# A layer norm chain, a planned start and a score product in 32-row strips, in one step, on eight cores

## The chip, the cores and the metric

The kernel runs on the 8 cores of one Trainium2 chip. Every core does two of the sixteen sequences and talks to no other core. The time is the device time of the slowest core in microseconds (us), taken as the median of several executions. The engines of a core are named as the profile names them: PE (TensorE matmul), PEld (TensorE weight load), DVE (VectorE), ACT (ScalarE), POOL (GpSimd), SP (SyncE, which starts the transfers).

## The reference, cut to what matters

```python
x = L0_attn_x                                   # (16, 256, 128)
x = x + 0.5 * ffn(layernorm(x), ...)            # shared weights in both halves
x = x + attention(layernorm(x), ...)
x = x + 0.5 * ffn(layernorm(x), ...)

def layernorm(x): return (x - mean) / sqrt(var + 1e-5)
def ffn(x):       # 8 experts of 128 x 256, the best two by softmax, and one shared expert
    y = sum(w[e] * (silu(x @ w_gate[e]) * (x @ w_up[e])) @ w_down[e]) + the shared expert
def attention(x): # 16 query heads, 4 key heads, head size 8, in two halves of 4
    a1, a2 = softmax(q1 k1'), softmax(q2 k2') applied to v1, v2, causal
    y = concat(a1 - lambda * a2, a1 + lambda * a2) @ Wo.T
```

## The kernel before

Each core runs six stages: the first feed-forward of its two sequences (`f` = 0, 1), attention of both (`b` = 0, 1), and the second feed-forward of both (`f` = 2, 3). A layer norm stands ahead of each, `norm(l)` for `l` = 0 to 5. In a feed-forward all nine experts are done for all 256 tokens: `gate_proj`, `up_proj` (six matmuls of 256 columns each, since a product is made of a high and a low part) and `down_proj`. `hidden` and `weigh` on DVE stand between, `spread` brings the token weights of the experts into rows.

The norm chain is `stats` and `moments` (DVE), `lifted` (DVE: minus the mean, and the variance plus epsilon), `power` (POOL: the root by a power, then the product with minus the mean), `normed` (ACT: two activations with scale and bias), `turn_x` (PE), `x_hi` (ACT), `x_lo` (DVE). After that PE can work on the sequence.

In attention a pass of four heads and both halves is made of `turn_q`, six units `scores` (first score product, whose maxima DVE takes in `score_max`), `turn_q2`, six units `mix` (second score product, keys as the standing side, less the row maximum), `exp` (ACT), `causal` (POOL), `values` (PE, four tiles of 32 columns side by side). Keys lie in `kb`, one 32-row strip per key head, with zeros in the other strips. Four of the six `mix` units multiply `kb` by the queries `q2` over all 128 rows.

The order on each engine is not written by hand. `plan()` walks through all steps with a duration for each (`PARTS`), the times at which data is expected (`LOADED`, `CLEARED`) and preferences (`AHEAD`, `PREFER`, `PATIENCE`), and gives a list per engine and a PSUM bank for each unit. The engines run these lists in order; only semaphores hold them. A time in `CLEARED` or `LOADED` orders the list and makes no engine wait.

At the start POOL makes constants: the identity, cleared tiles `qs`, `ks`, `v1`, `kb`, the ranks (`before`, `rank_bar`) and `pick`, the standing side of `spread`, whose matmuls use 16 rows of the array. PE does `WARM_UP[0]` matmuls of 512 columns on the identity before the first `turn_x`, and `WARM_UP[1]` after it. SP starts x of sequence 0, the small table, and the nine experts in turn.

Of the kernel before, what the change touches and what calls it, by code (L numbers as in the profile page):

```python
# [65 lines left out]
PREFER = {
    "add_att": 4.8, "add_y": 5.5, "all_odds": -1.7, "balance": -0.8, "below_one": 104, "best_two": 1.1,
    "causal": 8, "choose": -0.1, "clear_k": -21.7, "clear_q": -8.8, "clear_v": -31.1, "combine": -5.7,
    "compare": 1.3, "count": 5, "denominators": -11.5, "down_proj": -125.7, "exp": 7.7, "gate_max": 6.4,
    "gate_proj": -96.4, "gate_tanh": -1.2, "gated_v": -21.7, "guess": -34.8, "hidden": -42.8, "inverse": -16.4,  # L70
    "invert_two": 5.5, "keep_o": -0.4, "keep_qkv": -19.8, "keep_spread": 0.2, "keep_w": -8.3, "less_max": -50.1,
    "lifted": -0.8, "load_table": -6.5, "logits": 0.6, "lower": -0.4, "make_gain": -13.2, "make_ident": 19.4,
    "make_lambda": 20.1, "make_mask": -1.4, "make_ranks": 59.7, "make_rotary": 23.4, "mean_sq": 2.6, "mix": -4,
    "moments": 0.3, "newton": 1.8, "normalise": -23.7, "normed": -73.4, "odds": -0.7, "out_proj": 5.2,
    "place_k": -10.8, "place_q": 11.6, "place_q2": -0.4, "power": 6.8, "project": 0.2, "raise_two": 29.5,
    "rotate": 2, "row_max": -15.7, "scale_heads": 8.9, "score_max": -51.3, "scores": -5.1, "shift": -6.5,
    "shift_hi": -36.3, "silu": 14, "silu_mul": -42, "split_att_hi": 24.1, "split_att_lo": 4.4, "split_gate_hi":
    17, "split_gate_lo": 0.2, "split_hi": 9.7, "split_lo": -64.8, "spread": 5.3, "stack": 6, "stack_hi": -93,
    "stats": -2.3, "sum_two": 13.7, "times_lambda": 13.7, "turn_k": 2.4, "turn_o": -63.6, "turn_q": -155.5,
    "turn_q2": 0.1, "turn_w": 18.7, "turn_x": 8, "turn_y": 2.7, "turn_ya": 26.7, "up_proj": 3.9, "values": -1.1,  # L80
    "warm_up": 0.8, "weigh_v": -184.7, "weights": 2.5, "weights_hi": -29, "weights_lo": 26, "x_hi": 1.1, "x_lo":
    -7.5, "y_out": -4.9, "ya_hi": 16.5, "ya_lo": 2.5,
# [9 lines left out]
    "tensor": {"warm_up": "4.0", "turn_x": ".22", "logits": ".6", "turn_w": ".12", "spread": ".23", "gate_proj": ".69",  # L92
# [27 lines left out]
CLEARED = {"q": (0.6, 20.0), "v": (0.6, 60.0), "k": (20.0, 30.0), "mask": 50.0}  # L120
LOADED = {"x": 5.2, "small": 4.5, "expert": 6.4, "next": 1.75, "att": 21.5}


def plan():
# [25 lines left out]
    step(G, "make_ranks", at=4.0)  # L150
# [16 lines left out]
    def norm(l, after, at=0.0):  # L167
        step(V, "stats", l, after=after, at=at)
        step(V, "moments", l, after=[("stats", l)])
        step(V, "lifted", l, after=[("moments", l)])  # L170
        step(G, "power", l, after=[("lifted", l), ("make_ident",)])
        step(S, "normed", l, after=[("power", l), ("turn_x", l - 2) if l >= 2 else None])
        step(T, "turn_x", l, after=[("normed", l), ("make_ident",)])
        if l == 0:
            step(T, "warm_up", 1, after=[("turn_x", 0)])
        step(S, "x_hi", l, after=[("turn_x", l)])
        step(V, "x_lo", l, after=[("x_hi", l)], frees_bank=("turn_x", l))

    def gate(f, l):
# [14 lines left out]
        for q in range(E // 2):  # L194
            step(T, "spread", f, q, after=[("keep_w", f)])
# [201 lines left out]
def macaron(nc, x_in, small_in, experts, att_w, out):  # L397
# [4 lines left out]
    with ExitStack() as ctx:  # L402
# [35 lines left out]
        less_mean = sb("less_mean", [P, 2, SUB])  # L438
# [125 lines left out]
        def _(pool):  # L564
# [859 lines left out]
```

## Time and profile before

| | |
|---|---|
| median of 3 runs | 181.25 us (180.35 to 181.33) |
| the profiled execution, its own time | 180.73 us |
| its span on the slowest core (core 1) | 179.0 us |
| spans of the eight cores | 176.8 to 179.0 us |
| PE busy | 164.5 us, 92% of the span |
| DVE busy | 135.8 us, 76% |
| ACT busy, POOL busy | 94.3 us, 53.3 us |

The span runs from the first to the last instruction of a core; 1.7 us of the execution lie around it. Unless another core is named, rows are of core 1. A matmul's own length in the profile holds its latency, so the time that it takes of PE is read from one start to the next.

### The profile page before, as it was taken

How to read it: one execution, taken by the hardware profiler on the slowest of the kernel's cores; microseconds unless marked ns; L12 is line 12 of the kernel's file. 1: busy time of each engine (PE TensorE's matmuls, PEld its weight loads, DVE VectorE, ACT ScalarE, POOL GpSimd, SP SyncE). 2: the span in 40 equal slices, each digit the busy share in tenths (PEclk: the TensorE clock that was granted, in tenths of full speed). 3: DMA queues.
4: the chain of work that ended last, by engine and by line, in shares of the span. 5: the costliest groups of instructions: out<-in, count | busy, mean ns of one | idle time of the engine just before them, and what ended most of it. 6: DMA issues, size and time to landing. Idle time of an engine off the chain costs nothing.

```text
span 179.0 us, 3368 instructions; the slowest of 8 cores (176.8 to 179.0 us)
## 1 busy us (share of the span) xinstructions
PE 164.5 (92%) x1079; PEld 131.0 (73%) x1079; DVE 135.8 (76%) x427; ACT 94.3 (53%) x192; POOL 53.3 (30%) x123
## 2 busy tenths in 40 slices
PE   6429999999999988989998999999999999999992
PEld 5129898998999965445664577568768998999981
DVE  0464879864568996999996999866768989887870
ACT  3246456213942219578789667769845251362210
POOL 7979200000249202086450605725500100000000
PEclk9999999999999999999999999999999999999998
DMA  4996000000000000000000000000000000010001
GB/s 81 265 305 237 8 0 5 0 0 0 5 0 2 4 2 0 0 0 0 4 0 2 4 0 0 4 2 0 4 0 2 0 4 0 0 29 4 0 0 29
DMA packets 2688, 4.48 MB, mean 25 GB/s; under 512 B 368, under 2 KB 1520, under 8 KB 2672
## 3 DMA queue, kind: packets, MB, share of 16 engines
q1 hardware_dynamic: 2672, 4.27, 8.3%
q8 instruction: 9, 0.15, 0.4%
q14 instruction: 7, 0.06, 0.1%
HBM read 4.01 MB, written 0.26 MB: 24 GB/s over the span
## 4 chain that ended last, share of the span: by engine, by line
PE 50%; ACT 2%; DVE 1%; issue 1%; DVEq 0%; ACTq 0%
PE bank L1257 9%; PE bank L1188 6%; PE bank L1190 5%; PE bank L1189 5%; PE bank L1328 4%; PE bank L1317 4%; PE bank L1343 4%; PE bank L1316 3%; PE bank L1331 2%; PE bank L1357 2%; PE bank L1347 2%; PE bank L1225 1%; ACT kb L769 1%; PE bank L1292 1%; ACT q L777 1%
## 5 line engine op out<-in xcount | busy, mean ns | idle before, releaser
L1188 PE MATMUL bank<-x_hi,w_hi 128*128 128x256 f32 x144 | 47.9, 332 | 0.4 <-ACT act_g L746 0.4
L1189 PE MATMUL bank<-x_hi,w_lo 128*128 128x256 f32 x144 | 41.0, 285 | 0.0
L1190 PE MATMUL bank<-x_lo,w_hi 128*128 128x256 f32 x144 | 41.0, 284 | 0.0
L1257 PE MATMUL bank<-hid,w_raw 128*128 128x256 f32 x144 | 36.7, 380 | 0.2 <-DVE hid L998 0.2
L1092 DVE TENSOR_REDUCE mx<-bank 128x4 f32<-128x512 f32 x48 | 31.0, 683 | 4.3 <-PE bank L1317 4.0
L989 DVE TENSOR_TENSOR hid<-act_g,bank 128x512 f32<-128x512 f32 x36 | 24.6, 683 | 11.1 <-PE bank L1190 8.8
L684 POOL TENSOR_SCALAR_AFFINE_SELECT probs<-probs 128x256 f32<-128x256 f32 (+1 forms) x48 | 22.9, 486 | 26.4 <-ACT probs L794 25.2
L1188 PEld LDWEIGHTS bank<-x_hi,w_hi 128*128 128x128 f32 x144 | 28.0, 194 | 3.6 <-issue 1.3
L1189 PEld LDWEIGHTS bank<-x_hi,w_lo 128*128 128x128 f32 x144 | 28.1, 195 | 0.7
L1190 PEld LDWEIGHTS bank<-x_lo,w_hi 128*128 128x128 f32 x144 | 27.9, 194 | 0.0
L794 ACT ACTIVATE probs<-bank 128x512 f32<-128x512 f32 x48 | 26.4, 604 | 1.9 <-PE bank L1331 1.0
L1257 PEld LDWEIGHTS bank<-hid,w_raw 128*128 128x128 f32 x144 | 24.7, 189 | 3.1 <-DVE hid L998 0.6
L1317 PE MATMUL bank<-kb,q 128*128 128x512 f32 x48 | 23.4, 525 | 0.0
L998 DVE TENSOR_TENSOR hid<-hid,w_all 128x512 f32<-128x512 f32 x32 | 21.9, 686 | 0.6
L744 ACT ACTIVATE act_g<-bank 128x512 f32<-128x512 f32 x18 | 10.8, 602 | 19.0 <-PE bank L1190 18.9
L746 ACT ACTIVATE act_g<-bank 128x512 f32<-128x512 f32 x18 | 10.8, 597 | 18.5 <-PE bank L1190 13.2
L642 POOL TENSOR_TENSOR rstd<-rstd,minus_half 128x2 f32<-128x2 f32 x6 | 4.2, 701 | 50.1 <-DVE rstd L879 50.1
L980 DVE SCALAR_TENSOR_TENSOR act_g<-act_g,bank 128x512 f32<-128x512 f32 x18 | 12.3, 685 | 4.6 <-ACT act_g L744 4.4
L1316 PE MATMUL bank<-mask_b,ident_b 128*128 128x512 bf16 x32 | 12.3, 385 | 1.3 <-ACT kb L769 0.5
L1328 PE MATMUL bank<-q,kb 128*128 128x512 f32 x32 | 12.4, 430 | 0.4 <-ACT q L785 0.3
L1317 PEld LDWEIGHTS bank<-kb,q 128*128 128x128 f32 x48 | 9.3, 193 | 1.3 <-issue 1.1
L735 ACT COPY w_all<-bank 128x512 f32<-128x512 f32 x16 | 8.5, 595 | 3.2 <-PE bank L1225 3.2
(153 smaller groups left out, 251.6 us busy)
## 6 DMA issues: line engine op xcount, KB each, us to landing
w_raw<-in_experts_dram SPq DMA_DIRECT2D x9, 384.0 KB, 9.4
x_sb<-in_x_dram SPq DMA_DIRECT2D x2, 128.0 KB, 4.1
out_dram<-x_sb SPq DMA_DIRECT2D x2, 128.0 KB, 1.9
wa_raw<-in_att_w_dram SPq DMA_DIRECT2D x1, 176.0 KB, 10.1
small<-in_small_dram SPq DMA_DIRECT2D x1, 28.0 KB, 3.1
```

Of the source, the lines that this page charges most:

```text
L684: g.affine_select(out=v, in_=v, compare_op=ALU.is_ge, fill=0.0, base=0, pattern=pat, channel_multiplier=-1).then_inc(causal_done, 1)
L794: read_bank(s.activation(probs[:, hp % 2, j, :], ps_of("mix", b, u)[:], ACT.Exp, scale=float(HALF) ** -0.5), "mix", b, u)
L989: v.tensor_tensor(hid[:, c % 3, :], act_g[:, c % 2, :], u_ps[:], ALU.mult).then_inc(hid_done, 1)
L998: v.tensor_tensor(hv, hv, wv, ALU.mult).then_inc(weighed_dve, 1)
L1092: read_bank(v.tensor_reduce(mx[:, b, c, half, rep, :], ps_of("scores", b, u)[:].rearrange("p (r k) -> p r k", r=KVH), AX.X, ALU.max), "sco ...
L1188: t_.matmul(o, a_hi, m_hi, start=start, stop=False)
L1189: t_.matmul(o, a_lo, m_hi, start=False, stop=False)
L1190: return t_.matmul(o, a_hi, m_lo, start=False, stop=stop)
L1257: ins = t_.matmul(y_ps[:, 0:SEQ], w_raw[:, e, 2, k], hid[:, c % 3, m], start=n == 0 and h == 0, stop=n == NE - 1 and h == 1)
L1316: t_.matmul(o, ident_b[:], mask_b[:], start=True, stop=False)
L1317: t_.matmul(o, q1[:, half, rep, qt * P:(qt + 1) * P], kb[:, b, half, :, kt * P:(kt + 1) * P], start=not diagonal, stop=True).then_inc(unit ...
L1328: ins = t_.matmul(o[:], kb[:, b, half, j, 0:P], q2[:, half, i0:i0 + 2, :], start=True, stop=True)
```

## The change

The norm chain loses `lifted` and the product with minus the mean. POOL now adds epsilon to the variance and takes the root; `normed` moves from ACT to DVE, as two subtract-and-multiply instructions. `make_ranks` gives `pick` away to a step of its own, `make_pick`. The first warm-up has 13 matmuls and the second 2. Four of six `mix` units read only the 32 rows of their key head, from keys and from queries. All numbers of the planner are new, so the order on every engine is, too.

```diff
-WARM_UP = (10, 5)
-PATIENCE = 0.09
+WARM_UP = (13, 2)
+WARM_MATMUL = 0.215
+PATIENCE = 0.04
...
-AHEAD = (-308.7, -464.8, -40.9, -35.1, -24.5, -43.8)
+AHEAD = (-1142.4, -1297.3, -17.5, -10.6, 4, 1367.5)
...
-CLEARED = {"q": (0.6, 20.0), "v": (0.6, 60.0), "k": (20.0, 30.0), "mask": 50.0}
-LOADED = {"x": 5.2, "small": 4.5, "expert": 6.4, "next": 1.75, "att": 21.5}
+CLEARED = {"q": (9.0, 20.0), "v": (0.6, 60.0), "k": (20.0, 30.0), "mask": 50.0}
+LOADED = {"x": 5.0, "small": 4.7, "expert": 6.95, "next": 1.5, "att": 21.5}
...
-                self_.done(g.tensor_tensor(rstd[:, p], rstd[:, p], minus_half[:], ALU.pow))
-                g.tensor_tensor(less_mean[:, p], less_mean[:, p], rstd[:, p], ALU.mult).then_inc(rstd_done, 1)
+                self_.done(g.tensor_scalar(rstd[:, p], mv[:, p, :, 1], LN_EPS, None, ALU.add))
+                g.tensor_tensor(rstd[:, p], rstd[:, p], minus_half[:], ALU.pow).then_inc(rstd_done, 1)
...
-                for j in range(SUB):
-                    ins = s.activation(xn[:, p, j, :], x_sb[:, b, j, :], ACT.Identity, bias=less_mean[:, p, j:j + 1],
-                                       scale=rstd[:, p, j:j + 1])
-                ins.then_inc(xn_done, 1)
...
-                v.tensor_scalar(less_mean[:, p], mv[:, p, :, 0], -1.0, None, ALU.mult)
-                v.tensor_scalar(rstd[:, p], mv[:, p, :, 1], LN_EPS, None, ALU.add).then_inc(stats_done, 1)
+                ins.then_inc(stats_done, 1)
+
+            def normed(l):
+
+                p, b = l % 2, l % BATCH
+                dve.wait_ge(rstd_done, l + 1)
+                if l >= 2:
+                    dve.wait_ge(xT_done, l - 1)
+                for j in range(SUB):
+                    ins = v.tensor_scalar(xn[:, p, j, :], x_sb[:, b, j, :], mv[:, p, j, 0:1], rstd[:, p, j:j + 1],
+                                          ALU.subtract, ALU.mult)
+                ins.then_inc(xn_done, 1)
...
-                    ins = t_.matmul(o[:], kb[:, b, half, j, 0:P], q2[:, half, i0:i0 + 2, :], start=True, stop=True)
+                    strip = slice(GRP * j, GRP * j + GRP)
+                    ins = t_.matmul(o[:], kb[strip, b, half, j, 0:P], q2[strip, half, i0:i0 + 2, :], start=True, stop=True)
```

**The head of POOL's list.** From the identity to the first root; `rstd` is the root's tile, `qs`, `ks`, `v` and `kb` are cleared tiles. Before:

```order
L571 AFFINE_SELECT ident_r<-ident_r 128x128
L597 MEMSET qs 128x2048
L603 MEMSET ks 128x512
L604 MEMSET ks 128x16x2
L605 MEMSET v 128x512
L606 MEMSET v 128x16
L576 MEMSET before 128x64
L578 MEMSET rank_bar 128x2 x8
L579 MEMSET pick 16x1024
L580 AFFINE_SELECT before<-before 128x64
L583 AFFINE_SELECT pick<-pick 16x1024
L584 AFFINE_SELECT pick<-pick 16x1024
```

and now, from the selects of `pick` on:

```order
L589 AFFINE_SELECT pick<-pick 16x1024
L579 MEMSET rank_bar 128x2 x8
L580 MEMSET before 128x64
L581 AFFINE_SELECT before<-before 128x64
L608 MEMSET ks 128x512
L609 MEMSET ks 128x16x2
L610 MEMSET v 128x512
L611 MEMSET v 128x16
L647 TENSOR_SCALAR rstd<-mv 128x2
L648 TENSOR_TENSOR rstd<-rstd,minus_half 128x2
L602 MEMSET qs 128x2048
```

`pick` moved to the head, and the large clear of `qs` from ahead of all this to right behind the first root. In both lists the root stands behind all tables.

**The first `mix` units on PE.** L1316 and L1317 are a `scores` unit with its mask, L1317 alone one without, L1328 (now L1327) a `mix` unit over 512 columns, L1331 (now L1330) the two late ones, L1292 (now L1290) `turn_q2`. Before:

```order
L1316 MATMUL bank<-mask_b,ident_b 128x512
L1317 MATMUL bank<-kb,q 128x512
L1328 MATMUL bank<-q,kb 128x512 x2
L1317 MATMUL bank<-kb,q 128x512
L1328 MATMUL bank<-q,kb 128x512
L1316 MATMUL bank<-mask_b,ident_b 128x512
L1317 MATMUL bank<-kb,q 128x512
L1292 MATMUL bank<-ident_r,qs 128x128 x4
L1328 MATMUL bank<-q,kb 128x512
```

and now, where L1327 is the unit that reads 32 rows:

```order
L1314 MATMUL bank<-mask_b,ident_b 128x512
L1315 MATMUL bank<-kb,q 128x512
L1327 MATMUL bank<-q,kb 128x512 x2
L1315 MATMUL bank<-kb,q 128x512
L1327 MATMUL bank<-q,kb 128x512
L1314 MATMUL bank<-mask_b,ident_b 128x512
L1315 MATMUL bank<-kb,q 128x512
L1327 MATMUL bank<-q,kb 128x512
L1290 MATMUL bank<-ident_r,qs 128x128 x4
```

The order is nearly the same. Over the whole list the 32 units of L1327 stand in 24 groups with other matmuls between them, and six of the 48 ends of these groups lie against `values` or `turn_w`, which have tile shapes of their own.

**The `spread` matmuls on PE.** They have moved apart; here those of `f` = 1 (L1225, now L1223), between expert matmuls and `turn_y`. Before:

```order
L1265 MATMUL bank<-ident_r,y_sb 128x128 x2
L1225 MATMUL bank<-wt,pick 128x256 x8
L1188 MATMUL bank<-x_hi,w_hi 128x256
```

and now two of its four pieces:

```order
L1255 MATMUL bank<-hid,w_raw 128x256 x2
L1223 MATMUL bank<-wt,pick 128x256 x2
L1186 MATMUL bank<-x_hi,w_hi 128x256
...
L1263 MATMUL bank<-ident_r,y_sb 128x128 x2
L1223 MATMUL bank<-wt,pick 128x256 x2
L1186 MATMUL bank<-x_hi,w_hi 128x256
```

Over the whole list the 32 matmuls of `spread` stood in 6 groups and now stand in 10.

## Rows read from the trace of the kernel before

**Rows 1.** The page, part 1: busy time, share of the span, instructions.

```profile
PE 164.5 (92%) x1079; PEld 131.0 (73%) x1079; DVE 135.8 (76%) x427; ACT 94.3 (53%) x192; POOL 53.3 (30%) x123
```

**Rows 2.** Windows: stretch, length, busy of PE, PEld, DVE, ACT, POOL, clock, DMA.

```profile
80.00:131.00 51.00, 50.15 (x364) 33.07 (x368) 43.19 (x159) 39.36 (x80) 23.19 (x49) 1.00 0.01 2
20.00:60.00 40.00, 39.58 (x280) 36.47 (x280) 28.95 (x83) 18.58 (x38) 8.29 (x23) 1.00 0.01 1
```

**Rows 3.** Timeline of the first norm: start, length, engine, instruction, idle before.

```profile
8.68 0.69 POOL L642 TENSOR_TENSOR rstd<-rstd,minus_half 128x2 f32<-128x2 f32 x1
...
10.92 0.62 ACT L700 CAST w_hi<-w_raw 128x512 fp32r<-128x512 f32 x1 [2.65 <-DMA w_raw<-in_experts_dram]
...
11.44 0.88 ACT L717 ACTIVATE xn<-x_sb,less_mean,rstd 128x128 f32<-128x128 f32 x2
...
12.37 0.69 PE L1196 MATMUL bank<-ident_r,xn 128*128 128x128 f32 x2 [6.11 <-ACT xn L717]
...
13.50 0.42 DVE L883 TENSOR_TENSOR x_lo<-bank,x_hi 128x256 fp32r<-128x256 f32 x1
...
14.99 0.41 PE L1188 MATMUL bank<-x_hi,w_hi 128*128 128x256 f32 x1
15.21 0.41 PE L1189 MATMUL bank<-x_hi,w_lo 128*128 128x256 f32 x1
```

**Rows 4.** Timeline of POOL on core 7, from the identity to the root.

```profile
1.53 1.80 POOL L597 MEMSET qs<- 128x2048 f32 x1
3.27 0.52 POOL L603 MEMSET ks<- 128x512 f32 x1
...
4.54 0.15 POOL L576 MEMSET before<- 128x64 f32 x1
...
7.36 1.08 POOL L584 TENSOR_SCALAR_AFFINE_SELECT pick<-pick 16x1024 fp32r<-16x1024 f32 x1
```

**Rows 5.** Timeline of core 7: a small DVE instruction beside a POOL clear.

```profile
17.67 0.65 DVE L928 TENSOR_SCALAR th<-th 128x16 f32<-128x16 f32 x1
```

```profile
16.49 1.80 POOL L610 MEMSET kb<- 128x2048 f32 x1
```

**Rows 6.** Warm-up matmuls of core 1, then of core 7; a window of core 7.

```profile
1.63 4.63 PE L1184 MATMUL bank<-ident_r 128*128 128x512 f32 x10 [1.63 <-POOL ident_r L571]
```

```profile
1.63 3.88 PE L1184 MATMUL bank<-ident_r 128*128 128x512 f32 x10 [1.63 <-POOL ident_r L571]
```

```profile
10.00:14.00 4.00, 2.32 (x7) 1.93 (x8) 2.19 (x6) 3.50 (x8) 3.62 (x11) 0.50 1.00 328
```

**Rows 7.** Timeline of PE: core 1 at the fourth projection and first `down_proj`; core 7.

```profile
21.09 0.36 PE L1188 MATMUL bank<-x_hi,w_hi 128*128 128x256 f32 x1 [0.35 <-ACT act_g L746]
...
23.59 1.02 PE L1257 MATMUL bank<-hid,w_raw 128*128 128x256 f32 x4
```

```profile
21.68 1.02 PE L1257 MATMUL bank<-hid,w_raw 128*128 128x256 f32 x4
```

**Rows 8.** Spans and mean granted clocks of cores 1 and 7.

```profile
core 1: 179.0 us, clock 0.997
...
core 7: 176.8 us, clock 0.981
```

**Rows 9.** Timeline of PE around the `spread` matmuls of `f` = 0.

```profile
27.25 0.28 PE L1190 MATMUL bank<-x_lo,w_hi 128*128 128x256 f32 x1
27.46 1.17 PE L1225 MATMUL bank<-wt,pick 16*128 16x256 f32 x8
28.56 0.38 PE L1188 MATMUL bank<-x_hi,w_hi 128*128 128x256 f32 x1
28.78 0.28 PE L1189 MATMUL bank<-x_hi,w_lo 128*128 128x256 f32 x1
...
29.93 0.28 PE L1190 MATMUL bank<-x_lo,w_hi 128*128 128x256 f32 x1
```

**Rows 10.** Timeline of PE in attention: `mix`, `scores`, then `values`.

```profile
83.68 0.40 PE L1328 MATMUL bank<-q,kb 128*128 128x512 f32 x1
83.92 0.47 PE L1317 MATMUL bank<-kb,q 128*128 128x512 f32 x1
84.32 1.07 PE L1343 MATMUL bank<-probs,v 128*32 128x512 f32 x8
85.20 0.61 PE L1347 MATMUL bank<-probs,v 128*32 128x256 f32 x8
```

More of the change, by code:

```diff
@@ L59 @@
 SPLIT_BY_GPSIMD = ()
-WEIGH_BY_VECTOR = tuple(c for c in range(NE * RUNS) if ORDERS[c // NE][c % NE] != E)
+WEIGH_BY_VECTOR = (1, 2, 3, 4, 5, 6, 7, 8, 10, 11, 12, 13, 14, 15, 16, 17, 19, 20, 21, 22, 23, 24, 25, 26, 27, 28, 29, 30, 31, 32, 33, 34)
 WORK_BANKS = 5
-WARM_UP = (10, 5)
-PATIENCE = 0.09
-AHEAD = (-308.7, -464.8, -40.9, -35.1, -24.5, -43.8)
+WARM_UP = (13, 2)
+WARM_MATMUL = 0.215
+PATIENCE = 0.04
+AHEAD = (-1142.4, -1297.3, -17.5, -10.6, 4, 1367.5)
 PREFER = {
[L67 to L82, printed above, removed]
@@ new lines @@
+    -13.3, "logits": 7.2, "lower": 2.6, "make_gain": 37.7, "make_ident": -28.2, "make_lambda": -25.9,
+    "make_mask": -1.5, "make_pick": 5.6, "make_ranks": 0.6, "make_rotary": -28, "mean_sq": 25.2, "mix": 0.1,
+    "moments": 1.3, "newton": 9.6, "normalise": -1.6, "normed": 2.2, "odds": 15.2, "out_proj": 19.9, "place_k":
+    -17.8, "place_q": 11.3, "place_q2": 5.5, "power": -18.5, "project": 60.1, "raise_two": -0.9, "rotate": -5.9,
+    "row_max": 0.2, "scale_heads": 18.1, "score_max": -25.4, "scores": -1, "shift": -1.2, "shift_hi": -4.2,
@@ new lines @@
+    "silu": 2.5, "silu_mul": 4.2, "split_att_hi": -2.8, "split_att_lo": 23.5, "split_gate_hi": 1.5,
+    "split_gate_lo": -3, "split_hi": -15.2, "split_lo": -1.8, "spread": -13.1, "stack": 1.2, "stack_hi": -5.2,
+    "stats": -34.6, "sum_two": 12.3, "times_lambda": 1.4, "turn_k": 11.6, "turn_o": 2.3, "turn_q": -15.7,
+    "turn_q2": 41.4, "turn_w": 10.4, "turn_x": -1.8, "turn_y": -16.5, "turn_ya": 2.5, "up_proj": -13.5,
+    "values": 5.1, "warm_up": -0.1, "weigh_v": 19.7, "weights": -1.3, "weights_hi": -2.5, "weights_lo": -3.4,
@@ L83 @@
+    "x_hi": -26.5, "x_lo": 0.1, "y_out": -0.9, "ya_hi": -26.3, "ya_lo": -8.3,
 }
@@ L91 @@
 PARTS = {
-    "tensor": {"warm_up": "4.0", "turn_x": ".22", "logits": ".6", "turn_w": ".12", "spread": ".23", "gate_proj": ".69",
[3 rows of a table removed]
+    "tensor": {"turn_x": ".29", "logits": ".64", "turn_w": ".15", "spread": ".25", "gate_proj": ".72",
+               "up_proj": ".72", "down_proj": ".88", "turn_y": ".23", "project": ".68", "turn_k": ".22", "turn_q": ".36",
+               "turn_q2": ".33", "scores": ".25", "mix": ".25", "values": "1.45", "turn_o": ".37", "turn_ya": ".22", "out_proj": ".64"},
+    "scalar": {"load_table": ".2", "split_hi": ".52", "split_gate_hi": ".1", "split_att_hi": ".38",
                "x_hi": ".26", "gate_tanh": ".11", "keep_w": ".25", "keep_spread": ".48", "silu": ".48", "y_out": ".27",
@@ L149, in plan @@
     step(T, "warm_up", 0, after=[("make_ident",)])
-    step(G, "make_ranks", at=4.0)
+    step(G, "make_ranks", at=0.8)
+    step(G, "make_pick", at=0.8)
     step(G, "make_mask", at=CLEARED["mask"])
@@ L169, in norm @@
         step(V, "moments", l, after=[("stats", l)])
-        step(V, "lifted", l, after=[("moments", l)])
-        step(G, "power", l, after=[("lifted", l), ("make_ident",)])
-        step(S, "normed", l, after=[("power", l), ("turn_x", l - 2) if l >= 2 else None])
+        step(G, "power", l, after=[("moments", l), ("make_ident",)])
+        step(V, "normed", l, after=[("power", l), ("turn_x", l - 2) if l >= 2 else None])
         step(T, "turn_x", l, after=[("normed", l), ("make_ident",)])
@@ L194, in gate @@
         for q in range(E // 2):
-            step(T, "spread", f, q, after=[("keep_w", f)])
+            step(T, "spread", f, q, after=[("keep_w", f), ("make_pick",)])
             step(S, "keep_spread", f, q, after=[("spread", f, q)], frees_bank=("spread", f, q))
@@ L269, in plan @@
         stage = f
-        norm(f, [], at=LOADED["x"] + 3 * f)
+        norm(f, [], at=LOADED["x"] + 2.7 * f)
         gate(f, f)
```

30 lines of the change are left out of this document (14 added, 16 removed), and 9 rows, old and new, of the table PARTS.

## The prediction

> **What bounds the kernel now.** I read the busy times first, then windows, then the timeline of the start and of attention. PE is busy 92% of the span [rows 1], and where work flows it is busy nearly without a break: 39.58 of 40 us in the first feed-forwards, 50.15 of 51 us in attention [rows 2]. DVE has 43.19 of those 51 us, so it runs second. What PE does more of is therefore paid nearly in full, and what lets it begin earlier is won, if DVE keeps up.
>
> The start is the one long hole. PE does its warm-up from 1.63 us, then waits 6.11 us for `xn`; its first expert matmul starts at 14.99 [rows 3]. The root ran at 8.68 because POOL first made its tables, and `normed` stood on ACT behind a cast that waited for expert 2 until 10.92 [rows 3]. There PE runs at the lower of its two clock levels: 256-column matmuls start 0.22 us apart at 15 us [rows 3], and ten of them take 1.15 us, 0.115 each, from 28.78 to 29.93 [rows 9]. Core 7's window at 10 to 14 us shows the granted clock at 0.50, which is 1.2 GHz [rows 6].
>
> **The start, part by part.** POOL. `qs` is cleared at 1.53, the tables take from 4.54 to 8.44 = 3.9 us, the clears of `ks` and `v1` from 3.27 to 4.54 = 1.27 [rows 4]. Now, from 1.53: 3.9 + 1.27 = 6.7. I add 0.2 for the order within the tables, which waits twice on itself; then the added epsilon 0.2 (bounds 0 and 0.69, the root's own length) and the root 0.69 [rows 3]: it ends at 7.8, where it ended at 9.37. The statistics are in time: they were before, when POOL's tables and not they held the root, and they lose a DVE step.
>
> `normed` on DVE. Next on POOL, with nothing to hold it, comes the clear of `qs`, 1.80 us. In this trace a small tensor-scalar of DVE that met such a clear ended with it: on core 7 it took 0.65 us and ended at 18.32, the clear at 18.29 [rows 5]. `normed` is such an instruction and starts a signal later than the clear. So it ends not at 8.1 but at 7.8 + 1.8 + 0.2 = 9.8 (bounds for its two instructions: 0 and the 0.88 of ACT's pair [rows 3]; the row of rows 5 is nearest, so small). Before, it ended at 12.32. ACT loses 0.88 six times; it is not late anywhere, so that counts nothing.
>
> From there as before: `turn_x` to the end of `x_lo` took 12.37 to 13.92 = 1.55, so 9.85 + 1.55 = 11.4; DVE's `split_lo(0)` fits between. The five warm-ups that held PE to 14.99 are two. `logits` (now ahead of the experts, six matmuls at 0.21) ends at 12.7, and three projections of six at 0.213 end at 16.6. Before, the fourth projection began at 21.09 [rows 7]: 4.5 us later. It had then done `turn_x(1)` too, which costs 0.35 later on, so the lead is 4.1.
>
> The clock. Core 7 came up during the ten warm-ups (3.88 us instead of 4.63) and was at 0.50 again at 10 to 14 us [rows 6]; core 1's matmuls are 0.41 long at 15.21 and 0.36 at 21.09 [rows 3, 7], so it came up some 6 us after steady work began. Thirteen matmuls will bring up more cores during the warm-up, but PE then stands from about 6.5 or 7.2 to 9.85, as core 7 did at greater length, and I take it that the slowest core is down again and rises 6 us after 12.7, at 18.7. The two us of this behind 16.6 cost 1.0, being at half speed. What is left is 3.1. DVE must in that time split the same nine experts; it has 28.95 of 40 us [rows 2], which is slack of 11, but it comes late: I take 0.4 off. Start: **-2.7**, bounds -1.5 (DVE is late throughout) and -5.5 (the clock holds from the warm-up on, three projections and `logits` at half the time). That a lead lasts to the end is seen between cores: core 7 is 1.9 us ahead of core 1 at the first `down_proj` and 2.2 us shorter in span [rows 7, 8].
>
> **The strips.** A unit of 512 columns takes 0.24 us of PE from start to start [rows 10]; the stream of queries is as long with 32 rows as with 128. The nearest row for fewer rows is `spread`, which uses 16. From 27.25 to 28.78 ten matmuls of 256 columns start, which should be 1.15 us, and 1.53 pass: the step into the group is 0.21, the eight take 1.10 instead of 0.92, the one behind starts its follower 0.22 later [rows 9]. So 0.38 us go with one group that uses another part of the array, 0.19 at each end. There the next weights were not loaded ahead. The Trainium skill (TensorEngine Tiling, section Key Properties) says that changing the tiling mode drains TensorE; the trace agrees with its 0.38 us, and going by that rule alone I would charge the same ends.
>
> Now 24 groups of `mix` have this, 48 ends, of which 6 meet a change that is there already: 42 x 0.19 = **+8.0**. Bounds: 0 (only the 16-row form pays) and 24 x 0.38 = 9.1.
>
> In exchange, units that stand side by side in different strips may run together. The eight column-tile matmuls of `values` take 0.88 us from 84.32 to 85.20 [rows 10], where eight by 0.24 would be 1.9. 32 units in 24 groups leave 8 followers, so at most 8 x 0.24 = **-1.9**. Some will wait for a bank, lower bound 0; I take all, as their banks differ.
>
> `spread` in 10 groups instead of 6: 4 x 0.38 = **+1.5**, bounds 0 and 1.5.
>
> PE's own holes in attention, 51 - 50.15 = 0.85 us, can take up that much: **-0.85**.
>
> The other replanning and the shorter norms of `l` = 2 to 5 I cost at nothing: PE never waits for them, since the other sequence's work covers them; without that cover the chain is 0.9 us shorter each, a gain. DVE trades two short instructions for two, so its sum stays.
>
> **Sum**, against the profiled execution's 180.73 us (0.3% under the median of the runs, within their spread, so I take the sum as it is): 180.73 - 2.7 + 8.0 - 1.9 + 1.5 - 0.85 = **184.8 us**.
>
> **Rivals.**
> A, the strips are free: the 32-row form streams and loads like the full one, or the change of shape hides in waits for DVE. For: DVE is 85% busy in attention. Against: every `spread` group shows the 0.38, and PE's holes sum to 0.85 only. Time 180.73 - 2.7 + 1.5 = 179.5, with the side-by-side gain 177.6. Faster. It decides from a price per group under some 0.1 us. Chance 0.24.
> B, the start brings its upper bound (the clock holds, or DVE's `normed` slips ahead of the clear, which alone is 1.7): 180.73 - 5.5 + 6.75 = 182.0. Speaks for it that the wait between warm-up and `turn_x` halves. About the same. Chance 0.13.
> C, strips run together even across what stands between them. The Trainium skill (TensorE: Matmul & The Clock Gate, section Part 3) gives 3.07 times the speed for four 32-row tiles. In this kernel that would need groups of four, and of the 24 there is one. As a mechanism here it is three followers in each four units at 0.24 each, 24 x 0.24 = 5.8 less: 184.8 - 3.9 = 180.9. Chance 0.03.
> D, the lead at the start is lost to DVE or to late experts, and strips pay in full without company: 180.73 - 0.5 + 9.1 + 1.5 = 190.8 at the extreme, 187.0 if only the start's gain shrinks to 0.5. Slower. Chance 0.08.
> The forecast, strips charged and a lead of 1.5 to 4 us: 183 to 187, chance 0.52.
>
> **How the numbers follow.** 0.5% is about what a measurement of this kernel can tell from no change: 0.9 us, so 180.3 to 182.2 counts as the same. Faster: A, less its edge, and a fifth of B: 0.27. Same: most of B and C, edges: 0.13. Slower: the forecast, D: 0.60. The range reaches to A's upper value with the start a little better, 178.5, and over the forecast to 187.0; outside lie A with company (0.1) and D's worse part (0.07). The forecast alone is 183.0 to 187.0.
>
> **What would show it.** Right: `xn` written on DVE near 9.8 us, its end with POOL's `qs` clear; the first expert matmul near 12.7; L1327 with a weight load and its matmul starting together, and 0.19 us lost at each end of its groups; PE busy time up in attention, DVE's share down. Wrong: L1327 with the next start 0.24 us behind and its weights loaded ahead (A); xn near 8.1 or matmuls 0.12 apart from 10 us on (B); PE holes between 12 and 30 us beyond 2 us (D). If the stretch from the first `mix` to the last is not 5 us longer than its 50, the forecast fails.

## The result, and the profile after

The changed kernel takes **190.1 us** (median; 189.8 to 193.0) where the kernel before takes 180.9 (180.35 to 181.3): ratio 1.050, 95% interval 1.047 to 1.054. It is slower, as forecast, but by twice as much: 184.8 was predicted and 187.0 was the upper end of the range. The profiled execution took 190.09 us. Some executions of these kernels show several cores at a lower granted clock and take longer (here the 193.0; 192.5 in experiment 2, 197.9 in 6, 190.4 and 203.7 in 14), and the ranges given for the experiments leave these out.

The spans of the cores come first. The rows name the core, its span and its mean granted clock; before, the slowest and the fastest lay 2.2 us apart [rows 8].

```profile
core 0: 184.2 us, clock 0.972
...
core 2: 184.4 us, clock 0.963
...
core 6: 188.4 us, clock 0.961
core 7: 182.6 us, clock 0.981
```

Five cores lie at 182.5 to 182.8, two at 184.2 and 184.4, and core 6 alone at 188.4. (In two further runs core 6 is at 188.1 and 188.0, and in one of them core 7 at 188.4 as well.) The time is that of the slowest core, so the page is core 6's. Its busy times and the granted clock in 40 slices, against [rows 1]:

```profile
PE 173.7 (92%) x1074; PEld 133.2 (71%) x1079; DVE 142.7 (76%) x427; ACT 89.9 (48%) x180; POOL 52.3 (28%) x123
...
PEclk9957969999999999996999999999999999999998
```

The start came out as worked out. POOL's, DVE's and PE's timelines on core 1, against [rows 3]:

```profile
7.17 0.72 POOL L648 TENSOR_TENSOR rstd<-rstd,minus_half 128x2 f32<-128x2 f32 x1
7.84 1.80 POOL L602 MEMSET qs<- 128x2048 f32 x1
```

```profile
7.92 1.86 DVE L875 TENSOR_SCALAR xn<-x_sb,mv,rstd 128x128 f32<-128x128 f32 x2 [2.32 <-POOL rstd L648]
```

```profile
1.62 5.75 PE L1182 MATMUL bank<-ident_r 128*128 128x512 f32 x13 [1.62 <-POOL ident_r L573]
9.84 0.44 PE L1194 MATMUL bank<-ident_r,xn 128*128 128x128 f32 x2 [2.48 <-DVE xn L875]
...
12.57 0.56 PE L1186 MATMUL bank<-x_hi,w_hi 128*128 128x256 f32 x1
```

The norm ends 0.14 us behind POOL's clear (7.92 + 1.86 = 9.78; 7.84 + 1.80 = 9.64), and the first expert matmul starts at 12.57 where it started at 14.99. The first `down_proj` starts at 18.1 to 19.0 on the eight cores, where it started at 21.6 to 23.6.

Then core 6 loses it all in one place. POOL's and DVE's timelines there:

```profile
15.92 1.81 POOL L615 MEMSET kb<- 128x2048 f32 x1
17.67 1.81 POOL L602 MEMSET qs<- 128x2048 f32 x1
19.42 1.81 POOL L615 MEMSET kb<- 128x2048 f32 x1
```

```profile
16.44 4.81 DVE L926 TENSOR_SCALAR th<-th 128x16 f32<-128x16 f32 x1
16.52 4.73 DVE L841 TENSOR_TENSOR w_lo<-w_raw,w_hi 128x512 fp32r<-128x512 f32 x1
```

`th` is `below_one(0)`, the 16-column instruction that took 0.65 us in [rows 5]. Here it takes 4.81 us and ends at 21.25 with the third of three clears in a row. On core 7 the same instruction is held by the first clear only:

```profile
15.73 1.80 POOL L615 MEMSET kb<- 128x2048 f32 x1
```

```profile
16.25 1.32 DVE L926 TENSOR_SCALAR th<-th 128x16 f32<-128x16 f32 x1
16.33 1.24 DVE L841 TENSOR_TENSOR w_lo<-w_raw,w_hi 128x512 fp32r<-128x512 f32 x1
```

PE of core 6 runs out of split experts behind it, and its clock falls. PE's timeline, and the window that follows (columns as in [rows 2]):

```profile
18.46 1.03 PE L1255 MATMUL bank<-hid,w_raw 128*128 128x256 f32 x4
21.33 0.38 PE L1186 MATMUL bank<-x_hi,w_hi 128*128 128x256 f32 x1 [1.85 <-DVE w_lo L841]
...
23.38 0.56 PE L1186 MATMUL bank<-x_hi,w_hi 128*128 128x256 f32 x1 [1.07 <-DVE hid L987]
```

```profile
23.43:26.84 3.41, 3.41 (x16) 3.41 (x17) 2.36 (x8) 1.60 (x4) 0.00 (x0) 0.50 0.00 0
```

Two waits of 2.9 us together and 3.41 us at 1.2 GHz instead of 2.4, which loses 1.7 us of work: about 4.6. Core 6 is level with core 7 at its first `down_proj` (18.46 and 18.38) and 4.35 us behind at the same `down_proj` later on (46.35 and 42.00).

In attention, this is one lone strip (a unit that reads 32 rows) and one group of four on core 7:

```profile
81.12 0.40 PE L1315 MATMUL bank<-kb,q 128*128 128x512 f32 x1
81.45 0.50 PE L1327 MATMUL bank<-q,kb 32*128 32x512 f32 x1
81.88 0.39 PE L1314 MATMUL bank<-mask_b,ident_b 128*128 128x512 bf16 x1
...
121.19 0.50 PE L1327 MATMUL bank<-q,kb 32*128 32x512 f32 x4
122.05 0.48 PE L1330 MATMUL bank<-q,kb 128*128 128x256 f32 x2 [0.36 <-ACT o_sb L796]
```

A full unit followed its like 0.24 us behind [rows 10]. The strip starts 0.33 behind the unit ahead, and what comes after it starts 0.43 later. The four strips of one group all start within 0.01 us and take as long as one.

Where the time goes, from starts in the timelines of an undisturbed core of after and the slowest before:

| stretch | before, core 1 | after, core 7 | difference | after, core 6 |
|---|---|---|---|---|
| to the first `mix` | 77.54 | 76.42 | -1.1 | 80.76 |
| first to last `mix` | 50.15 | 54.00 | +3.9 | 55.41 |
| behind it, to the end of the span | 51.3 | 52.2 | +0.9 | 52.2 |
| span | 179.0 | 182.6 | +3.6 | 188.4 |

So the cores that nothing disturbed are 3.6 us longer than the slowest before, and core 6 adds 4.35 us before attention and 1.4 in it. The 1.1 us of lead is against the slowest core before; core 7 itself came to its first `mix` at 75.66 then and comes at 76.42 now.

### The profile page after: what moved, and what is told of

The parts are those of the page before. It is cut to its first block, busy times and chain, and to the rows that moved or that the text cites. A ratio compares the mean times of both kernels' runs of the same rounds, so it can differ in the third digit from the quotient of the medians.

```text
span 188.4 us, 3351 instructions; the slowest of 8 cores (182.5 to 188.4 us)
## 1 busy us (share of the span) xinstructions
PE 173.7 (92%) x1074; PEld 133.2 (71%) x1079; DVE 142.7 (76%) x427; ACT 89.9 (48%) x180; POOL 52.3 (28%) x123
## 4 chain that ended last, share of the span: by engine, by line
PE 53%; DVE 2%; ACT 1%; issue 0%
PE bank L1255 8%; PE bank L1186 6%; PE bank L1315 6%; PE bank L1187 5%; PE bank L1188 5%; PE bank L1327 5%; PE bank L1342 4%; PE bank L1314 3%; PE bank L1330 2%; PE bank L1356 2%; PE bank L1346 2%; PE bank L1290 2%; PE bank L1223 2%; DVE mx L1090 1%; PE bank L1263 0%; ACT o_sb L796 0%
## 5 line engine op out<-in xcount | busy, mean ns | idle before, releaser
L1186 PE MATMUL bank<-x_hi,w_hi 128*128 128x256 f32 x144 | 48.7, 338 | 3.4 <-DVE w_lo L841 1.8
L1187 PE MATMUL bank<-x_hi,w_lo 128*128 128x256 f32 x144 | 41.9, 291 | 0.0
L1188 PE MATMUL bank<-x_lo,w_hi 128*128 128x256 f32 x144 | 41.8, 291 | 0.0
L1186 PEld LDWEIGHTS bank<-x_hi,w_hi 128*128 128x128 f32 x144 | 28.8, 200 | 7.9 <-DVE w_lo L841 2.2
L1187 PEld LDWEIGHTS bank<-x_hi,w_lo 128*128 128x128 f32 x144 | 28.9, 201 | 0.5
L1188 PEld LDWEIGHTS bank<-x_lo,w_hi 128*128 128x128 f32 x144 | 28.7, 199 | 0.0
L1315 PE MATMUL bank<-kb,q 128*128 128x512 f32 x48 | 25.4, 554 | 0.1
L740 ACT ACTIVATE act_g<-bank 128x512 f32<-128x512 f32 x18 | 10.7, 596 | 25.0 <-PE bank L1188 16.1
L647 POOL TENSOR_SCALAR rstd<-mv 128x2 f32<-128x2 f32 x6 | 1.5, 248 | 55.5 <-DVE mv L865 55.5
L1327 PE MATMUL bank<-q,kb 32*128 32x512 f32 x32 | 12.3, 503 | 0.3 <-ACT q L779 0.2
L1314 PE MATMUL bank<-mask_b,ident_b 128*128 128x512 bf16 x27 | 10.4, 385 | 0.9 <-DVE mx L1090 0.7
## 6 DMA issues: line engine op xcount, KB each, us to landing
wa_raw<-in_att_w_dram SPq DMA_DIRECT2D x1, 176.0 KB, 9.7
```

Source lines behind the costliest of these rows:

```text
L1186: t_.matmul(o, a_hi, m_hi, start=start, stop=False)
L1187: t_.matmul(o, a_lo, m_hi, start=False, stop=False)
L1188: return t_.matmul(o, a_hi, m_lo, start=False, stop=stop)
L1314: t_.matmul(o, ident_b[:], mask_b[:], start=True, stop=False)
L1315: t_.matmul(o, q1[:, half, rep, qt * P:(qt + 1) * P], kb[:, b, half, :, kt * P:(kt + 1) * P], start=not diagonal, stop=True).then_inc(unit ...
L1327: ins = t_.matmul(o[:], kb[strip, b, half, j, 0:P], q2[strip, half, i0:i0 + 2, :], start=True, stop=True)
```

## The experiments

Each was timed beside the kernel before on the same chip. Single runs are given where one core's lateness is the subject itself.

**1. Full rows again.** The order of steps stays that of after.

```diff
-                    strip = slice(GRP * j, GRP * j + GRP)
-                    ins = t_.matmul(o[:], kb[strip, b, half, j, 0:P], q2[strip, half, i0:i0 + 2, :], ...)
+                    ins = t_.matmul(o[:], kb[:, b, half, j, 0:P], q2[:, half, i0:i0 + 2, :], ...)
```

> The changed kernel with the second score product back on all 128 rows of keys and queries, in the same order of steps; nothing else differs. Theory 1 (the changes of shape cost about 0.27 us for each of the 24 groups, less 0.24 for each strip that has company): the stretch from the first to the last product of this kind falls from 54.0 to about 50 us on the undisturbed cores, their spans from 182.6 to about 178.5; core 6 keeps its long stall before 21 us and stays about 5.5 us longer than the others, so the time is 186. Theory 2 (the strips also cause the stretches at a clock of 0.50 near 80 to 88 us on cores 0, 2 and 6): these vanish and core 6 comes down by 1.2 us more, 185. Theory 3 (strips stream as cheaply as full rows and the lost time in attention is the new plan's): no change, 190.

Measured: three of ten runs at 181.4 to 181.6 us, seven at 183.9 to 186.3. The stretch of `mix` is 50.36 to 50.43 us on all eight cores. In the three good runs every core lies at 178.8 to 179.9; in each of the others one core or two, and not always the same, is 3.1 to 5.6 us longer. So strips cost 3.6 us on the undisturbed cores (theory 3 falls), and lateness of this kind needs neither strips nor core 6. The run that was profiled had none: on all its cores the same instruction took about 1.3 us. That the late cores of the other seven runs suffer the same hold is inferred, from these runs and those of experiments 3 and 10.

**2. Clears later**, strips kept.

```diff
             def clear_q(b):
+                if b == 1:
+                    pool.wait_ge(xn_done, 2)
...
             def clear_k(b):
+                pool.wait_ge(xn_done, 2)
```

> The changed kernel, strips and all, where POOL begins its three clears in a row (keys, queries, keys) only when the second norm is written, near 23 us, so that no small tensor-scalar instruction of DVE can meet them; the order of every engine is the same. Theory 1 (on core 6 DVE's small tensor-scalar is held by all three clears, 4.8 us instead of 1.3, and PE waits behind it and loses its clock): core 6 falls to the others' 182.6, the slowest core becomes one of those with a stretch at 0.50 near 80 us (184.2), and the time is 185 to 186. Theory 2 (core 6 is late for another reason: its experts, its data, its clock): the time stays at 190.

Measured: 186.1 us (185.7 to 186.3), ratio 1.028 (1.024 to 1.032). Theory 1: in these four runs the late core is gone with the clears moved by 7 us and not one step of any engine reordered. A fifth run took 192.5 us, with cores 5 and 7 at 187.2 and 190.7 and mean clocks of 0.954 and 0.937; it has no trace, and its cause is not known. The four runs still have cores at 183.7 to 184.6 us with mean clock 0.963 to 0.972, which in the profiled run is the core with a stretch at 0.50 in attention.

**3. Both.**

> Both of the two edits before: full rows, and the three clears after the second norm. What is left of the change is the rearranged norm chain, the tables ahead of the root, the 13 warm-up matmuls and the new plan. Theory 1: spans about 178.5, time 180, which is no gain over the kernel before, although the start is earlier: the new plan's eleven groups of spread and its holes have used up the lead. Theory 2 (the start's lead is kept to the end and only strips and the stall ate it): 180.9 less 2.7 to 4, so 177 to 178.

Measured: 181.5 us, ten runs from 181.0 to 181.6, ratio 1.0024 (1.0009 to 1.0039). No run of the ten has a late core, where seven of experiment 1's had. Theory 1: norm chain, warm-up and new plan together gain nothing; they cost 0.4 us. The windows of the `mix` stretch on core 7, experiment 2 and then experiment 3:

```profile
76.10:130.10 54.00, 52.89 (x348) 31.06 (x348) 44.69 (x165) 40.03 (x79) 23.30 (x50) 1.00 0.00 1
```

```profile
76.35:126.72 50.37, 49.22 (x348) 32.07 (x348) 43.87 (x165) 39.34 (x79) 23.24 (x51) 1.00 0.00 1
```

The same 348 matmuls, at the same clock: PE is busy 3.67 us longer and idle as long, 1.1 us. In sum nothing of the strips' cost hid in PE's holes.

**4. The kernel before with strips alone.**

> The kernel before with nothing changed but the second score product on 32-row strips; its plan has 23 groups of them, with nine followers. Theory 1 (0.27 us a group, less 0.24 a follower): 6.2 less 2.2 = 4.0 us slower, 184.9. Theory 2 (the price that was forecast, 0.19 at each of about 44 ends, less followers): 5.5 slower and more, 186.5. Theory 3 (strips are free in a plan where they were full): 181 or less.

Measured: 184.5 us (184.2 to 184.6), ratio 1.019 (1.017 to 1.022); the stretch goes from 49.9 to 53.3 on seven cores. With 24 groups and 8 followers, (3.6 + 8 x 0.235) / 24 = 0.23 us a group; here, with 23 and 9, (3.4 + 9 x 0.235) / 23 = 0.24. Two plans, one price, if each follower is worth 0.235; experiment 14 puts both a little lower.

**5. The first clear of the queries later**, on the kernel of experiment 3.

```diff
             def clear_q(b):
+                pool.wait_ge(xn_done, b + 1)
```

> The kernel of full rows and later clears, with POOL's first clear of the queries begun only when the first norm is written, so that nothing of POOL runs while DVE writes it. Theory 1 (DVE's small tensor-scalar ends with the clear that it meets): the first norm is written near 8.1 us instead of 9.8, the first expert matmul starts near 11.1 instead of 12.6 to 12.8, and 1 to 1.7 us reach the end: 180.2. Theory 2 (the start is then held by the split of the first expert on ACT and DVE): the norm is early and the first expert matmul is not; 181.4 as without it.

Measured: **179.8 us** (179.5 to 179.8), ratio 0.992 (0.989 to 0.9945). DVE's norm, now with nothing of POOL beside it:

```profile
7.93 0.60 DVE L877 TENSOR_SCALAR xn<-x_sb,mv,rstd 128x128 f32<-128x128 f32 x2 [2.02 <-POOL rstd L650]
```

0.60 us instead of 1.86; the first expert matmul starts at 10.7 to 11.5 instead of 12.6 to 12.9, and 1.7 us reach the end.

**6 and 7. A plan that groups**, with full rows and with strips.

```diff
+STAY, TURN = 10, 0.2
...
-                picks.append(max((...), key=lambda x: way[x[1]] + ahead[x[1]] - x[0]))
+                picks.append(max((...), key=lambda x: way[x[1]] + ahead[x[1]] - x[0]
+                                 + (STAY if e == T and form(x[1]) == shape != "full" else 0)))
```

> The kernel of experiment 5 with a planner that charges 0.2 us for each change of tile shape on PE and prefers to stay in a 16- or 32-row shape: it puts the second score product in 8 groups of four and spread in 5 groups, where there were 24 and 11. Here the product still uses all 128 rows, so this run shows what the new order is worth without strips. Theory 1: six spread groups fewer at 0.27 to 0.38 are 1.6 to 2.3 us less, and waits for banks and for ACT behind four products in a row cost up to as much: 178 to 181. Theory 2 (four banks filled at once starve the rest): 182 and more.

> The same order as experiment 6, with the product on 32-row strips. Theory 1 (a group pays about 0.27 us once for its two ends, and each strip after the first in a group is free, 0.235 us less): 8 x 0.27 - 24 x 0.235 = 3.5 us of PE time less than experiment 6; where PE waits for ACT's exponentials some of it is not seen, so 1.5 to 3.5 us less. Theory 2 (each strip pays for itself, grouped or not): 24 to 32 times 0.2 more than experiment 6, 5 us slower.

Measured: 183.3 and 183.0 us, ratios 1.011 (1.007 to 1.0155) and 1.011 (1.008 to 1.014). The order alone costs 3.5 us against experiment 5: theory 2 of experiment 6. In experiment 7 neither theory's size holds. Strips in fours cost nothing, against 4.6 us when scattered (experiments 2 and 3), and they win nothing. The clock has a part in both times that I have not taken out: in the profiled runs four cores of experiment 6 have a stretch at 0.50 between 64 and 80 us, and all eight of experiment 7 between 74 and 92. PE on core 0:

```profile
79.10 1.23 PE L1342 MATMUL bank<-q,kb 32*128 32x512 f32 x4
```

Four strips that could take 0.5 us spread over 1.23. ACT does seven `exp` in 3.76 us there, 0.54 each, and two of the four strips start 0.15 us behind the end of one. I read it as their banks coming free one by one; no run tests that.

**8. The new start in the order of before.** PE keeps before's order; the norm, the clears and DVE's first twelve steps are exchanged by hand.

```diff
+    PLAN["scalar"] = [x for x in PLAN["scalar"] if x[0] != "normed"]
+    first = [("split_gate_lo", ()), ("stats", (0,)), ("moments", (0,)), ("normed", (0,)), ("split_lo", (0,)), ("x_lo", (0,)), ...]
+    PLAN["vector"] = first + [x for x in PLAN["vector"] if x not in first]
```

> The order and the tables of numbers of the kernel before, full rows, with only the start exchanged: norm on DVE, epsilon on POOL, 13 and 2 warm-up matmuls, the clear of the queries behind the second norm and the three clears behind the gate's weights, and DVE's first twelve steps put in an order that serves the first sequence. Theory 1 (the lead at the start is worth its full size, and the new plan gave it away): the first expert matmul near 11.5 instead of 14 to 15.5, span of the slowest core 179.0 - 3 = 176, time 177 to 178. Theory 2 (a lead at the start is always used up by late experts or DVE before 45 us): 180 to 181.

Measured: 185.3 us (184.0 to 185.6), ratio 1.021 (1.017 to 1.026): both theories miss, and the experiment does not answer its question. ACT on core 7 shows what I overlooked:

```profile
11.45 0.62 ACT L710 CAST w_hi<-w_raw 128x512 fp32r<-128x512 f32 x1 [2.26 <-DMA w_raw<-in_experts_dram]
13.52 0.62 ACT L710 CAST w_hi<-w_raw 128x512 fp32r<-128x512 f32 x1 [1.45 <-DMA w_raw<-in_experts_dram]
14.04 0.37 ACT L722 CAST x_hi<-bank 128x256 fp32r<-128x256 f32 x1
```

In before's order ACT casts the third and fourth expert ahead of `x_hi(0)`, and they have not landed. The norm was there at 8.3 us and PE began its experts at 14.9. PE waits 5.64 us for `x_lo` there. It seems that the start needs the new plan's first steps on ACT too; no run exchanges them alone.

**9. Spread in fewer groups**, on the kernel of experiment 5: the same preference, for `spread` only and without the charge, so that attention keeps its order.

> The kernel of experiment 5 with one thing more: where PE has just done a step of spread, the planner prefers another one. Attention keeps its order; spread stands in 7 groups instead of 11, with neighbours of the feed-forward moved around it. Theory 1 (a group of 16-row steps costs PE 0.3 us, as the 0.38 of the rows before, less where its ends coincide with other changes): 4 x 0.3 = 1.2 us less, 178.6. Theory 2 (the feed-forwards are held by DVE, the groups hide in its waits): 179.8 as before.

Measured: 179.1 us (179.0 to 179.3), ratio 0.989 (0.986 to 0.993). That is 0.63 us less than experiment 5 for four groups, 0.16 each, half of theory 1's price. The two ran on different chips and the intervals of their ratios overlap, but the cores with a mean clock of 1.000 say the same: spans of 175.2 to 175.4 us instead of 175.9 to 176.0.

**10. The same clears, another form of the held instruction**, on the kernel of experiment 1. The half falls out when the weights are normalised.

```diff
-                v.tensor_scalar(th1[:], th[:], -1.0, 1.0, ALU.mult, ALU.add)
+                v.scalar_tensor_tensor(
+                    out=th1[:], in0=th[:], scalar=-1.0, in1=minus_half[:].rearrange("p (j e) -> p j e", e=1).broadcast_to((P, SUB, E)),
+                    op0=ALU.add, op1=ALU.mult)
```

> The kernel of experiment 1 (full rows, the three clears of POOL in their old place), where DVE's small step that was held is written as a scalar-tensor-tensor with a tensor of constants, (th - 1) x -0.5, instead of a tensor-scalar; the factor of one half falls out of the normalised weights. Theory 1 (only the tensor-scalar form is held by POOL's clears, and the stall of 3 to 5.7 us on one core or another is its hold over all three): the instruction takes 0.2 us on every core, no run shows a stall, and all runs lie near 181.4 as in experiment 3, where 7 of 10 of experiment 1 were at 183.9 to 186.3. Theory 2 (any instruction of DVE can be held there, or the stall has another cause): stalls as in experiment 1.

Measured: 181.2 us, twelve runs from 181.0 to 181.6, none with a late core; ratio 1.0012 (0.9994 to 1.0029). POOL's clear and DVE on core 7:

```profile
15.68 1.80 POOL L615 MEMSET kb<- 128x2048 f32 x1
16.20 0.17 DVE L926 SCALAR_TENSOR_TENSOR th<-th,minus_half 128x16 f32<-128x16 f32 x1
16.28 0.69 DVE L841 TENSOR_TENSOR w_lo<-w_raw,w_hi 128x512 fp32r<-128x512 f32 x1
```

0.17 us in the middle of the clear, and the split behind it 0.69: theory 1. It is the tensor-scalar form that is held.

**11. Seventeen warm-up matmuls**, on the kernel of experiment 5.

```diff
-                for _ in range(WARM_UP[k]):
+                for _ in range((17, 2)[k]):
```

> The kernel of experiment 5 with 17 warm-up matmuls ahead of the first turn instead of 13, the order as it was. There they end near 6.9 to 7.1 us and PE then stands 1.5 to 1.7 us until the norm is there at 8.6. Theory 1 (it is this pause that lets the clock fall on seven of eight cores; core 6 alone kept full speed and has a span of 175.9 against 177 to 178): with the pause gone more cores keep it, spans 176, time 178. Theory 2 (the clock falls whatever PE does there, for the matmuls of the first norm and the wait for experts behind it are too thin): no change, 179.8. Against both: on a core whose clock is still low at 6 us four more warm-ups take 1.7 us and make the first turn later by up to 0.3.

Measured: **178.1 us** (177.85 to 178.5), ratio 0.984 (0.981 to 0.987). Windows of 7 to 11 us on core 7, experiment 5 and then 11:

```profile
7.00:11.00 4.00, 1.99 (x10) 1.47 (x9) 2.61 (x7) 1.63 (x4) 2.61 (x3) 0.86 0.96 294
```

```profile
7.00:11.00 4.00, 3.38 (x18) 2.37 (x17) 2.73 (x9) 2.13 (x4) 2.61 (x3) 1.00 1.01 307
```

In experiment 5 this core's clock was at 0.52 of full over the next 6 us; in the profiled run of experiment 11 all eight cores have a mean clock of 0.997 or more, all first expert matmuls start at 10.7, and all spans are 175.9 to 176.1. Theory 1, to 0.1 us. The length of the pause alone does not decide: in experiment 5 PE stood 1.05 us on core 1, which fell, and 1.65 on core 6, which kept full speed.

**12. Experiments 9 and 11 together.**

> Experiments 9 and 11 together: full rows, later clears, spread in 7 groups, 17 warm-up matmuls. If the two gains add up, 179.76 - 0.63 - 1.63 = 177.5 us. If the lead at the start is partly lost to DVE in this order, 178.1 as in experiment 11.

Measured: **178.0 us** (177.4 to 178.15), ratio 0.983 (0.980 to 0.985). It beats both kernels, but by no more than 0.2 over experiment 11: most cores keep the gain of fewer spread groups (in the profiled runs spans of 175.3 to 175.7 against 175.9 to 176.1), but in the other four runs one core or two are at 176.0 to 176.4, and the time is theirs. Why these are late I don't know.

**13 and 14. Other strips**, on the kernel of experiment 2: halves of 64 rows, and the first 32 rows for all four. In experiment 14 three of four heads get products of the wrong rows.

```diff
-                    strip = slice(GRP * j, GRP * j + GRP)
+                    strip = slice(2 * GRP * (j // 2), 2 * GRP * (j // 2) + 2 * GRP)     # 13
+                    strip = slice(0, GRP)                                               # 14
```

> The kernel of experiment 2 (strips, later clears) with the first four products of each six on the 64-row half that holds their strip, so that the other 32 rows of keys in it are zeros. Of the 8 followers in its 24 groups 7 now stand in the same half as the one ahead. Theory 1 (a group pays about 0.23 us for the change of shape, whatever the shape, and a follower is free only in other rows of the array): 24 x 0.23 - 1 x 0.235 = 5.3 us more than full rows, a stretch from first to last product of 55.7 us against 54.0, and 1.6 us more than experiment 2: 187.7. Theory 2 (the price belongs to 32 rows alone): a stretch near 50.4 and 181.5.

> The kernel of experiment 2 with all four products of a group on the first 32 rows; this leaves the second product of three of every four heads wrong. All 24 groups change shape as before, and no follower stands in other rows. Theory 1 (same price for a group, no company): a stretch of 50.4 + 24 x 0.23 = 55.9 us, 1.9 more than experiment 2, so 188. Theory 2 (followers start at once in the same strip too, so company is not a matter of the rows): a stretch of 54.0 and 186.1.

Measured: 187.0 us (185.4 to 187.2), ratio 1.031 (1.026 to 1.035), and 186.7 and 187.4, ratio 1.033 (1.029 to 1.037). The stretches are 54.7 and 55.0 us on the undisturbed cores, against 54.0 with strips and 50.4 with full rows. The group of four on core 7, 13 and then 14, against 0.50 us in after:

```profile
121.38 0.74 PE L1330 MATMUL bank<-q,kb 64*128 64x512 f32 x4
```

```profile
121.64 1.19 PE L1330 MATMUL bank<-q,kb 32*128 32x512 f32 x4
```

Theory 1 in kind: 64 rows pay for the change of shape too, and company needs other rows: pairs in one half start 0.33 us apart, pairs across halves 0.01. In size both stretches are about 1 us under what I expected. Part of it is in PE's holes: in experiment 14 PE is busy 54.35 of the 54.99 us, idle 0.64 where experiment 3 has 1.15. So its 24 groups take 54.35 - 49.22 = 5.1 us of PE, 0.21 each. In after PE is busy 52.90 us there; company is worth 1.45 us of PE, and 0.36 of that is stood out again behind the group of four.

## Why the prediction was wrong

Its direction was right. That its sum nearly fits an undisturbed core (it says +4.1, and 182.6 against 179.0 is +3.6) is luck: the terms for strips, 8.0 - 1.9 - 0.85 = 5.25, came to 3.6, and those for start and spread, -2.7 + 1.5 = -1.2, came to +0.4 in experiment 3. The two errors cancel. The step that failed is the one on **the other replanning, costed at nothing because "PE never waits for them, since the other sequence's work covers them"**, together with the rule taken from [rows 5], that a small instruction ends with the clear it meets. I used that rule for `normed` and one clear and did not ask it for `below_one(0)`, which is the very instruction of [rows 5]. POOL makes three clears in a row. Before, they began at 12.99 on core 7 and only the last was left when `below_one` came at 17.67. Now POOL's second root, which stands ahead of the clears, waits for DVE's second `moments` until 13.23; before, it ran at 10.51. POOL on core 7, before and after:

```profile
12.99 1.80 POOL L610 MEMSET kb<- 128x2048 f32 x1
```

```profile
13.23 0.37 POOL L647 TENSOR_SCALAR rstd<-mv 128x2 f32<-128x2 f32 x1 [3.58 <-DVE mv L865]
```

So the clears begin at 15.5 to 15.9, DVE's gate comes earlier (16.0 to 16.4), and it meets the first of three. A wait of 1.3 us is hidden on seven cores (PE is busy 17.93 of the 18 us from 12 to 30 on core 7); a hold over all three is 4.8 us, where I had priced one clear, 1.8. Experiment 2 takes the late core away, and the counts of experiments 1, 3 and 10 agree: late cores in seven runs of ten with the clears in place, none in the ten of experiment 3 with them moved, none in twelve with the other form. Rival D let DVE or late experts eat the lead at the start, but no more than that: 2.2 us. A loss larger than the lead was in no case of mine. Its extreme, 190.8, lies near the 190.1 by accident, as it charges strips 9.1 us without company; its sign, holes of PE beyond 2 us between 12 and 30, did come true on core 6 (15.01 of 18 us busy).

The Trainium skill (GPSIMD Engine Reference, section Specifications) says that GpSimd shares its SBUF interfaces with VectorE, and that they contend with its instructions in a 2-port perf mode or with two SBUF inputs. The Trainium skill (VectorE: DVE Perf Modes, section Mode 2×_2P) gives that mode to fp32 `tensor_scalar` and denies it to `tensor_tensor`. The trace agrees on the first kind: 4.81 and 1.32 us for the tensor-scalar. It does not show the second kind beside these clears, and here the measurement decides: 0.17 us for the scalar-tensor-tensor in the same place and 0.69 for the tensor-tensor behind it, both with two SBUF inputs, while the clears only write. Why DVE gets in between two clears on one core and not on another no run here shows.

**Start, -2.7.** The places were right: norm at 9.78 against 9.8, first expert matmul at 12.57 against 12.7, five warm-ups become two, the clock down again, and up at 16.6 on core 6 (matmuls of 0.41 us until 16.2, of 0.28 from 16.7) against 18.7. The lead over the slowest core before is 1.1 us at the first `mix`, and it does not last: experiment 3, which has the new start and plan without strips and hold, is 0.4 us slower than before, where the forecast says 1.2 faster. The 0.4 taken off for DVE was lost and more.

**Strips, +8.0.** The term was too high: 24 groups cost 24 x 0.23 = 5.5 us, or 5.1 of PE by experiment 14. The 0.38 of [rows 9] is the price of a group of 16-row matmuls of 256 columns and did not carry over. The load of the weights was not hidden, as forecast, but the end ahead of a strip cost 0.09 us or less and only the end behind it 0.19.

**Company, -1.9.** About as forecast: 1.9 with a follower taken at 0.235, 1.45 of PE by experiment 14. On core 7 of after seven of the eight followers start 0.003 to 0.004 us behind the strip ahead, the other 0.10. Experiments 13 and 14 show that it comes from standing in other rows. The Trainium skill (TensorEngine Tiling, section Key Properties) says "Tiles operate independently", and the trace agrees: four strips start within 0.01 us.

**Holes, -0.85.** None of it in sum: PE's idle time in the stretch is the same 1.1 us with and without strips. Without company (experiment 14) 0.5 us is taken up, and with it as much comes back, 0.36 behind the group of four. So 5.5 - 1.9 = 3.6 where the forecast had 8.0 - 1.9 - 0.85 = 5.25. My own test, a stretch at least 5 us longer, fails with 3.9 to 4.1.

**Spread, +1.5.** I had counted 10 groups; in the trace of after they are 11, five more than before. A group is worth 0.16 us in experiment 9, so five are 0.8 and not 1.5. What else the new plan loses, from the start to the first `mix` and behind attention, I have not traced to single steps.

**Not in the forecast: the clock in attention.** Cores 0, 2 and 6 have a stretch of 3.4 us at 0.50 between 79 and 89 us, which costs 1.2 to 1.4 us (stretches of 55.1 to 55.4 instead of 54.0). It adds about 1 us to the slowest core: experiments 2 and 3 differ by 4.6 in time and by 3.6 in the stretch. In the profiled runs it shows with strips (after, 2, 7 and 14, not 4 or 13) and never with full rows in the order of after (1, 3, 5), but also with full rows in the grouping order of experiment 6. What in PE's work brings it down is open.

Put together, from 180.7 of before: undisturbed cores +3.6; core 6's stall +4.35; its stretch at half speed in attention +1.4; 190.1.

## What to carry to other kernels

Where one engine runs several long memory instructions in a row, look for every instruction of the other engine that can be held (here the tensor-scalar form of DVE) and that the change moves against them, and price the hold at the whole row of them, not at one. With eight cores and the slowest as the time, what befalls one core in nine is paid in most runs (9 late cores of 80 in experiment 1, in seven runs of ten): look at spans core by core before reading the page of the slowest. A narrow tile shape paid for its changes in every order tried here, and in groups of four it only broke even; who empties the banks is worth asking before grouping.

## What the runs showed of the hardware that was not expected

- A DVE tensor-scalar of 16 columns can be held over three POOL clears in a row, 4.81 us, though POOL's clears are separate instructions; on other cores it slipped in behind the first, after 1.32.
- An instruction behind the held one is recorded as started (16.52) and ends with it (21.25): two long records, one cause.
- Four warm-up matmuls too few cost 1.6 us of the whole: with pauses of 1.05 to 2.04 us ahead of the first turn the clock fell on seven of eight cores in the profiled run, and with four more matmuls there all eight have a mean of 0.997 or above.
- The price of changing the array's shape was 0.21 to 0.23 us a group for 32 rows and 512 columns, and 64 rows did not avoid it.
- The granted clock in a trace can miss a slow stretch. Before, core 1 has 1.00 from 14 to 20 us, while its 256-column matmuls start 0.21 to 0.22 us apart, twice the 0.115 of later. So its mean of 0.997 [rows 8] does not mean a fast start; the starts tell.
